# First products of 28 feed-forward tiles moved into the last batch's attention, ternary weights made in the prologue

## What was changed

The ternary weights are made in the prologue in eight units (ScalarE takes the sum of magnitudes and a sign, VectorE scales and rounds), stored as bf16, turned by 16 transposing transfers in the odd pairs from 1 to 31 and stored in turned form in the even pairs, and loaded back as fp32r by GpSimd's queue. The rows of the first two feed-forward chunks are normalised and turned beside pairs 52 to 59 with the machinery of the attention's chunks. The low-rank weights are made beside pair 56 (`LOWP`). Beside pairs 57 to 63 (`UPP` on) four first products run in each, 28 in all; ScalarE's relu of each goes to a scratch in memory (`rsc`). The feed-forward loads these back for its first 28 tiles, squares them on ScalarE instead of VectorE and runs only their second products. VectorE adds all the probabilities in the last batch again, where TensorE had taken a share. Buffers are laid out anew; x2 has three buffers instead of two.

```diff
+LOWP = NPAIR - NP
+UPP = LOWP + 1
+NUP = 4 * (NPAIR - UPP)
+UNIT_AT = (2, 4, 6, 8, 11, 13, 15, 18)
+TURN_P = 1
+UP_PIECES = {0: ((0, 0, 6),), 1: ((0, 6, 9), (1, 0, 3)), 2: ((1, 3, 9),), 3: ((2, 0, 6),), 4: ((2, 6, 9), (3, 0, 3)),
+             5: ((3, 3, 9),)}
 def part_of(P):
-    return (P // 4 + 3, P % 4) if P // 4 + 3 < NC else None
+    return (P // 4 + 3, P % 4) if P // 4 + 3 < NC + 2 else None
...
+        def sync_ternary(e, i):
+            e.wait_ge(s_tern, i + 1)
+            e.dma_start(tna[i], tt[:, i % 2, :]).then_inc(s_tna[i % 2], 16)
+        def sync_turn_ternary(e, v):
+            i, half = divmod(v, 2)
+            e.wait_ge(s_tna[i % 2], 16 * (i // 2 + 1))
+            if v:
+                e.wait_ge(s_tts, 16 * v)
+            e.dma_start_transpose(tu[:], tna[i][:, 1024 * half:1024 * half + 1024]).then_inc(s_tu, 16)
+        def sync_store_up(e, uu):
+            e.wait_ge(s_rb, uu + 1)
+            e.dma_start(rsc[uu], rbs[:, uu % 2, :]).then_inc(s_rbs[uu % 2], 16)
+        def sync_load_up(e, uu):
+            e.wait_ge(s_rbs[uu % 2], 16 * (uu // 2 + 1))
+            if uu >= 4:
+                e.wait_ge(s_sb, uu - 3)
+            else:
+                e.wait_ge(s_sum, 2 * NPAIR - 1)
+            e.dma_start(rbl[:, uu % 4, :], rsc[uu]).then_inc(s_rbl[uu % 4], 16)
...
             for T in range(24):
                 sync_store(e, T)
+                if T - 2 in UNIT_AT:
+                    i = UNIT_AT.index(T - 2)
+                    sync_ternary(e, i)
+                    if i + 2 < 8:
+                        sync_weights(e, i + 2)
...
+                    if d == 3 and 0 <= P - TURN_P < 32:
+                        if (P - TURN_P) % 2 == 0:
+                            sync_turn_ternary(e, (P - TURN_P) // 2)
+                        else:
+                            sync_turned(e, (P - TURN_P) // 2)
...
+                    if P >= UPP and d in (2, 3, 5, 6):
+                        sync_store_up(e, 4 * (P - UPP) + (2, 3, 5, 6).index(d))
...
 # tensor_program, in slot d of pair P
-                    late = 3 * P + 24 >= 24 * B and d < 6
-                    if gg >= 2 and not late:
+                    if gg >= 2:
                         pe_pv(e, gg - 2)
                     pe_score(e, P, k, 1)
                     pe_score(e, P, k + 1, 0)
-                    if late:
-                        pe_pv(e, gg - 2)
...
+                    if P >= UPP and d in UP_PIECES:
+                        for a, n0, n1 in UP_PIECES[d]:
+                            pe_early_up(e, P, a, n0, n1)
+                    if P == LOWP:
+                        if d == 0:
+                            pe_low_rank_u(e)
+                        if 2 <= d < 6:
+                            pe_low_rank_weights(e, d - 2)
+                        if d == 6:
+                            pe_low_rank_v(e)
+                    if d == 7 and P in (LOWP, LOWP + 4):
+                        pe_low_rank(e, (P - LOWP) // 4)
-                    if P > NPAIR - NP and d in TERNARY:
-                        pe_ternary(e, P - (NPAIR - NP) - 1, TERNARY.index(d))
...
 # tensor_program, feed-forward
-                    pe_up(e, n, i)
+                    if 16 * n + i >= NUP:
+                        pe_late_up(e, n, i)
...
 # scalar_program, prologue
+                if T in UNIT_AT:
+                    act_magnitudes(e, UNIT_AT.index(T))
+                if T - 2 in UNIT_AT:
+                    act_ternary(e, UNIT_AT.index(T - 2))
...
 # scalar_program, feed-forward
+                    if uu >= NUP:
+                        e.wait_ge(s_up, uu + 1)
+                        if uu >= NUP + 2:
+                            e.wait_ge(s_sb, uu - 1)
+                        e.activation(rb[:, uu % 2, :], ps[:, 4 + uu % 2, :], ACT.Relu, scale=scf[:, 0, i:i + 1]) \
+                            .then_inc(s_rb, 1)
+                    else:
+                        e.wait_ge(s_rbl[uu % 4], 16 * (uu // 4 + 1))
+                        if uu >= 2:
+                            e.wait_ge(s_hl, uu - 1)
+                        e.activation(sb2[uu % 2][:], rbl[:, uu % 4, :], ACT.Square).then_inc(s_sb, 1)
```

More of the change, by code:

```diff
@@ L126, in build @@
         scp = sbuf(top, "scp", [128, 4, 4])
-        scq = sbuf(top, "scq", [128, 4, 4])
+        mv2 = sbuf(top, "mv2", [128, 4, 2])
+        st62 = sbuf(top, "st62", [128, 4, 6])
+        rs2 = sbuf(top, "rs2", [128, 16])
+        ln2 = sbuf(top, "ln2", [128, 24])
+        with ExitStack() as al:
+            tu = sbuf(al, "tu", [128, 8, 128], BF16)
+        us = sbuf(top, "us", [128, 16, RANK])
+        fba = sbuf(top, "fba", [128, 128])
+        on1 = sbuf(top, "on1", [128, 128])
         eps5, eps6, neglam, gatec = small[:, 0:1], small[:, 1:2], small[:, 2:3], small[:, 3:4]
+        magic = small[:, 4:5]
         dt_ = small[:, 8:16]
@@ L156, in build @@
         wqh = sbuf(g1, "wqh", [128, 4, 3 * E], FR)
         wql = sbuf(g1, "wql", [128, 4, 3 * E], FR)
-        xth = sbuf(g1, "xth", [128, 2, 4, 512], FR)
-        xtl = sbuf(g1, "xtl", [128, 2, 4, 512], FR)
+        xt1 = sbuf(g1, "xt1", [128, 2, 4, 512], FR)
+        with ExitStack() as al:
+            tP = sbuf(al, "tP", [128, 16, E], FR)
+        xt0 = sbuf(g1, "xt0", [128, 2, 4, 512], FR)
         xin = sbuf(g1, "xin", [128, 4, E])
+        with ExitStack() as al:
+            fbm = sbuf(al, "fbm", [128, 8, 128])
+            ut = sbuf(al, "ut", [128, 2, 128])
+            vtl = sbuf(al, "vtl", [128, 4, 128], FR)
@@ L161, in build @@
         stg = sbuf(g1, "stg", [128, 2, 2, 512], FR)
-        vsg = sbuf(g1, "vsg", [128, 2, E])
[L164 to L179, removed]
+        with ExitStack() as al:
+            rbs = sbuf(al, "rbs", [128, 2, 512])
@@ L181, in build @@
+        with ExitStack() as al:
+            prow = sbuf(al, "prow", [128, E])
+            dg = sbuf(al, "dg", [128, 4, 128])
+        vsg = sbuf(g1, "vsg", [128, 2, E])
         with ExitStack() as al:
@@ L184, in build @@
             stp = sbuf(al, "stp", [128, STG, 2, 512], FR)
+        with ExitStack() as al:
+            yh = sbuf(al, "yh", [128, 2, 4, 512], FR)
+            yl = sbuf(al, "yl", [128, 2, 4, 512], FR)
         pr = sbuf(g1, "pr", [128, NPB, 2, 2, 512])
+        with ExitStack() as al:
+            rbl = sbuf(al, "rbl", [128, 4, 512])
+            xn = sbuf(al, "xn", [128, 4, E])
         acc = sbuf(g1, "acc", [128, 2, 2 * S])
+        with ExitStack() as al:
+            hh_ = sbuf(al, "hh_", [128, 3, 512], FR)
+            sb2a = sbuf(al, "sb2a", [128, 512])
+            with ExitStack() as al2:
+                wf0 = sbuf(al2, "wf0", [128, HID])
+            x20 = sbuf(al, "x20", [128, 4, E])
         qst = sbuf(g1, "qst", [128, RING, 2, S], FR)
+        with ExitStack() as al:
+            hl_ = sbuf(al, "hl_", [128, 3, 512], FR)
+            sb2b = sbuf(al, "sb2b", [128, 512])
+            x21 = sbuf(al, "x21", [128, 4, E])
         kst = sbuf(g1, "kst", [128, RING, 2, S], FR)
+        with ExitStack() as al:
+            rb = sbuf(al, "rb", [128, 2, 512])
         vst = sbuf(g1, "vst", [128, RING, 8, 64])
+        with ExitStack() as al:
+            tt = sbuf(al, "tt", [128, 2, HID], BF16)
+        with ExitStack() as al:
+            x22 = sbuf(al, "x22", [128, 4, E])
         woh = sbuf(g1, "woh", [128, 4, E], FR)
+        with ExitStack() as al:
+            wf1 = sbuf(al, "wf1", [128, HID])
+        with ExitStack() as al:
+            fo = sbuf(al, "fo", [128, 4, E])
         wol = sbuf(g1, "wol", [128, 4, E], FR)
@@ L225, in build @@
         s_wf = [sem(f"s_wf{k}") for k in range(2)]
-        s_u, s_fb = sem("s_u"), sem("s_fb")
-        s_x2l = [sem(f"s_x2l{k}") for k in range(2)]
+        s_u, s_fb, s_vr, s_tu, s_tts, s_tPl = (sem(n) for n in ("s_u", "s_fb", "s_vr", "s_tu", "s_tts", "s_tPl"))
+        s_tTl = [sem(f"s_tTl{k}") for k in range(4)]
+        s_tna = [sem(f"s_tna{k}") for k in range(2)]
+        s_rbs = [sem(f"s_rbs{k}") for k in range(2)]
+        s_rbl = [sem(f"s_rbl{k}") for k in range(4)]
+        s_x2l = [sem(f"s_x2l{k}") for k in range(3)]
         s_out = [sem(f"s_out{k}") for k in range(4)]
@@ L304, in gpsimd_program @@
                 e.memset(kst[64 * hh + 32:64 * hh + 64, :, :, :].bitcast(F32), 1.0).then_inc(s_pool, 1)
[L306 to L307 removed]
+            e.wait_ge(s_tts, 16 * 16)
             e.memset(fba[:], 0.0).then_inc(s_pool, 1)
[L309 to L312 removed]
+            e.wait_ge(s_fb, 16 * 8)
+            stored(e, 8 * NC - 2)
+            stored(e, 8 * NC - 1)
+            e.wait_ge(s_qx, 8 * NC)
             for t8 in range(8):
                 e.tensor_scalar(fbm[:, t8, :], fba[:], ind[:, t8:t8 + 1], None, ALU.mult).then_inc(s_fbm, 1)
[L316 to L317 removed]
+            e.wait_ge(s_tile, 24 * B)
+            e.memset(vrep[:], 0.0).then_inc(s_pool, 1)
+            for i in range(4):
+                e.dma_start(tT[:, 4 * i:4 * i + 4, :, :].rearrange("p t k n -> p (t k n)"),
```

(175 more changed lines are left out.)

472 lines of the change are left out of this document (185 added, 287 removed).

## The program it belongs to

```python
# x: (8, 1024, 512)
x = x + attention(layernorm(x))                  # a1 - lam * a2, RMS norm of each head, @ wo
def bitlinear(y, w):                             # w_fc: (2048, 512), w_proj: (512, 2048)
    scale = clip(mean(abs(w), axis=1), 1e-5)
    tern = clip(round(w / scale), -1, 1)
    return y @ (tern * scale[:, None]).T
y = layernorm(x)
h = bitlinear(y, w_fc) + gate * (y @ v.T @ fast_b.T @ u.T)     # rank 16
r = maximum(h, 0)
x = x + bitlinear(r * r, w_proj)
```

## The kernel as it stood

| | |
|---|---|
| time, median of 3 | 3834.18 us (3832.46 to 3834.82) |
| profiled execution: its span | 3832.1 us |
| TensorE busy | 3758.7 us (98%) |
| VectorE busy | 3175.8 us (83%) |
| ScalarE busy | 2822.2 us (74%) |
| moved by DMA | 304.70 MB |
| exponentials L1057 | 2048 of 1030 ns, from about 100 to 2758 us |
| first products L743 | first at 2777.2 us, last at 3820.0 us |
| chain that ended last, by engine | PE 83%, ACT 10%, issue 3%, DVE 3% |

### Profiler output for the unedited kernel

How to read it: one execution, slowest core, us unless ns; L and a number is a source line. 1 busy time by engine, 2 the same in 40 slices (tenths; PEclk the granted TensorE clock), 3 DMA queues, 4 the chain that set the end, 5 groups by cost and what they waited for, 6 DMA issues and landing times.

```text
span 3832.1 us, 57684 instructions
## 1 busy us (share of the span) xinstructions
PE 3758.7 (98%) x21960; PEld 2078.1 (54%) x21960; DVE 3175.8 (83%) x3070; ACT 2822.2 (74%) x3681; POOL 27.3 (1%) x30
## 2 busy tenths in 40 slices
PE   8999999999999999999999999999899999999999
PEld 6344444444444444444444444333388888888887
DVE  5899999999999999999999999999955555555554
ACT  3889889898988989999898898988733333333333
POOL 0000000000000000000000000000100000000000
PEclk9999999999999999999999999999999999999999
DMA  6444444444444444344344334434110101001010
GB/s 194 111 93 95 94 101 94 94 102 92 99 97 97 93 98 100 93 100 97 92 97 100 91 87 99 106 77 98 45 31 23 44 23 34 33 28 39 22 44 22
DMA packets 213108, 304.70 MB, mean 80 GB/s; under 512 B 90352, under 2 KB 110832, under 8 KB 212272
## 3 DMA queue, kind: packets, MB, share of 16 engines
q1 hardware_dynamic: 212656, 300.31, 32.7%
q10 hardware_dynamic: 128, 0.03, 0.0%
HBM read 180.72 MB, written 117.44 MB: 78 GB/s over the span
## 4 chain that ended last, share of the span: by engine, by line
PE 83%; ACT 10%; issue 3%; DVE 3%; DMA 0%; ACTq 0%; SPq 0%; DVEq 0%
PE ps L661 19%; PE ps L636 15%; PE ps L762 12%; PE ps L743 12%; PE ps L572 10%; ACT pr L1057 7%; PE ps L719 5%; PE ps L575 3%; PE ps L685 3%; DVE acc L1405 2%; PE ps L748 2%; ACT xin L1007 1%; ACT rl L1063 1%; PE ps L796 1%; PE ps L544 1%
## 5 line engine op out<-in xcount | busy, mean ns | idle before, releaser
L1057 ACT ACTIVATE pr<-ps 128x1024 f32<-128x1024 f32 x2048 | 1983.6, 1030 | 235.9 <-PE ps L636 229.6
L1405 DVE TENSOR_TENSOR acc<-acc,pr 128x2048 f32<-128x2048 f32 x752 | 1719.4, 2286 | 45.9 <-ACT pr L1057 16.5
L661 PE MATMUL ps<-pr,vst 128*32 128x512 f32 x8192 | 1017.3, 600 | 0.0
L636 PE MATMUL ps<-qst,kst 50*128 50x512 f32 x4096 | 806.0, 461 | 44.2 <-ACT pr L1057 41.9
L636 PEld LDWEIGHTS ps<-qst,kst 50*128 50x128 f32 x4096 | 342.0, 184 | 724.0 <-ACT pr L1057 540.0
L1215 ACT ACTIVATE rb<-ps,scf 128x512 f32<-128x512 f32 x256 | 176.4, 689 | 395.8 <-PE ps L748 395.8
L661 PEld LDWEIGHTS ps<-pr,vst 128*32 128x32 f32 x8192 | 209.0, 109 | 432.6 <-issue 416.4
L1640 DVE TENSOR_TENSOR sb<-rb 128x512 f32<-128x512 f32 x256 | 177.1, 692 | 273.9 <-ACT rb L1215 271.7
L743 PE MATMUL ps<-yh,tT 128*128 128x512 f32 x1024 | 401.6, 392 | 0.0
L762 PE MATMUL ps<-tP,hh_ 128*128 128x512 f32 x1024 | 398.6, 389 | 0.5 <-DVE hl_ L1645 0.5
L743 PE MATMUL ps<-yl,tT 128*128 128x512 f32 x1024 | 398.5, 389 | 0.0
(11 more groups left out here) (171 smaller groups left out, 3447.7 us busy)
## 6 DMA issues: line engine op xcount, KB each, us to landing
qst<-q_scratch SPq DMA_DIRECT2D x128, 256.0 KB, 4.7
kst<-k_scratch SPq DMA_DIRECT2D x128, 256.0 KB, 7.0
q_scratch<-stg SPq DMA_DIRECT2D x112, 256.0 KB
k_scratch<-stg SPq DMA_DIRECT2D x112, 256.0 KB
qst<-q_scratch SPq DMA_DIRECT2D x128, 128.0 KB, 5.1
kst<-k_scratch SPq DMA_DIRECT2D x128, 128.0 KB, 7.7
vst<-v_scratch SPq DMA_DIRECT2D x128, 128.0 KB, 4.7
xr<-in_L_attn_x_dram SPq DMA_DIRECT2D x64, 256.0 KB
```

Source lines behind the costliest of these rows:

```text
L636: ins = e.matmul(ps[:, 2 * c + hh, :], kst[rows, r, j, t * 128:(t + 1) * 128], qst[rows, r, j, c * 512:(c + 1) * 512], start=True, stop=True)
L661: ins = e.matmul(ps[32 * c4:32 * c4 + 32, 4 + j, :], vst[:, r, t, 32 * hh:32 * hh + 32], pr[:, sl, c, hh, :], start=(t == 0), stop=(t == 7 ...
L1057: e.activation(pr[:, sl, c, :, :], ps[:, 2 * c:2 * c + 2, :], ACT.Exp, scale=SCALE).then_inc(s_exp, 1)
L1405: e.tensor_tensor(acc[:, j, :], old, new, ALU.add).then_inc(s_add, 1)
```

## Measured

New time over old: 0.9978, so close to no change.

| | |
|---|---|
| time after, median of 11 | 3824.41 us (3821.69 to 3826.71) |
| time before beside it, median of 11 | 3833.8 us (3831.02 to 3835.28) |
| ratio | 0.9978, 95% interval 0.9969 to 0.9986 |
| profiled execution after: its span | 3822.8 us |
| moved by DMA, before and after | 304.70 MB, 342.45 MB |

The kernel is 0.2% faster: 9 us, where 39 were forecast. The exponentials divide both traces into three parts. The end of the last one is its start plus 1.0 us. This is the row of all exponentials after the change (shortest, median and longest in ns, first and last start in us); before, the same row says 99.3 to 2756.7.

The account below looks back on a forecast made before the run. TensorE was taken to set the end in every stage the change touches. 3834 - 55 - 16 + 14 + 10 + 6 + 2 = 3795 us, range 3772 to 3822.

Parts of the forecast that it names:

- the prologue's overlap: Prologue: 8 MB of weights to load and 4 MB to store, 43 us of transfer against 34 us idle, costs 10 us.
- First products leave the feed-forward: Feed-forward: 28 first products of 9 matmuls at 0.220 us each go, saving 55 us.
- The turnover shrinks by 16 us: Between last probabilities and first product: the 20 us turnover shrinks to last value products and sums, saving 16 us.
- Bubbles from the reloads: Feed-forward: 28 steps have 8 matmuls (1.76 us) to cover two ScalarE passes and a 256 KB reload; 6 us allowed.
- The early products nearly fit: Last-batch pairs: 36 matmuls added in each of seven, like three projection tiles, whose pairs took 40.0 us; within 14 us.
- normalising two more chunks: Pairs 52 to 59: go from about 40.3 to 41.5 us; with low-rank weights in pair 56 and friction, 14 us.
- The transposing transfers cost 2 us: Attention pairs: the 16 transposing transfers have slack there and cost 2 us.
- The strongest way to the other side: Prologue pays all 43 us, transposing transfers 32 us by holding SyncE's queue: 3858 us; chance of slower 0.09.

## Afterwards

### Why the forecast missed by 29 us of 39

**The main cause.** Moving the making of the ternary weights into the prologue delayed the first exponential by 36.0 us, from 99.3 to 135.3 us. This gave back most of the 59.1 us that turnover and feed-forward gained; 13.8 us went in the attention. The step of the forecast that failed is the prologue's overlap: it set 43 us of added transfer against 34 us in which the DMA engines were idle, let that idle time be filled, and took 10 us of delay. The added transfer time was well estimated (39 us measured, 104 busy against 66). But the engines' idle time stayed at 31 us. Each weight load was released by a pass of ScalarE that stood behind its wait for the load before, so the added transfers became links of the prologue's chain (the weight loads are 23% of it) instead of filling gaps, and while they ran they held up the prologue's own transfers.

Of the 36 us the runs account for so much:

| taken away | first exponential | worth |
|---|---|---|
| nothing | 135.3 us | |
| ScalarE's wait for a load ahead of the pass (the sign) that releases the next load: order swapped | 129.1 us | 6.2 us |
| six of eight weight loads, 6.3 MB | 114.7 us | 20.6 us |
| only the waits for these six, with the same bytes still read (into memory) | 127.2 us | 8.1 us |
| the six loads and six stores | 110.2 us | 4.5 us more than the loads |
| the six loads and 21 us of ScalarE's passes | 110.1 us | 4.6 us more than the loads |

The loads with their waits are the largest share. By the run that kept the traffic and took the waits away, it is roughly 12.5 us as traffic, which holds up the next chunk of x (a wait of 12.7 us in that run) and SyncE's own issues (7.0 us for two stores there, otherwise 1.2), and 8.1 us as ScalarE's waits in order; the split is rough, since those transfers also write memory and come closer together. Stores and ScalarE's passes are an eighth each. If the last two add up, about 6 us are left for what no run took away: the first two loads, VectorE's passes and two stores. Each first exponential is read from one execution, and with the prologue left alone it differed by 1.3 us between two kernels.

In the prologue TensorE's clock also fell along with its work: the granted clock was 0.77 from 60 to 100 us, with TensorE busy for 17.9 of 40 us, where before the change it was 0.96 with 34.9 us busy. How much of the 36 us that is was not measured apart.

**First products leave the feed-forward, 55 us less.** Right. Matmuls there still take 400 / 1815 = 0.220 us, and 28 x 9 fewer are 55.5 us.

**The turnover shrinks by 16 us.** Right in mechanism, 2 us too much: from the last exponential to the first feed-forward matmul it was 19.5 us (2757.7 to 2777.2) and is 5.4 us (2807.5 to 2812.9).

**Bubbles from the reloads, 6 us.** Less than half of what they were. 55.5 + 14.1 - 59.1 leaves 10.5 us. And the forecast counted as a cost in the attention, but not as a gain here, that the second chunk's turning and low-rank products left the feed-forward as well: 24 matmuls, 3 to 4 us by an estimate from the rate. So the bubbles are about 14 us. These are the first 60 us of the feed-forward, before and then after (us, PE, PEld, DVE, ACT, POOL busy with counts, clock, DMA share, GB/s):

```profile
2777.20:2837.20 60.00, 58.92 (x265) 47.72 (x264) 31.09 (x55) 22.85 (x39) 0.00 (x0) 1.00 0.06 18
```

```profile
2812.90:2872.90 60.00, 47.87 (x192) 37.68 (x189) 28.23 (x53) 27.83 (x50) 0.00 (x0) 0.89 0.51 157
```

TensorE ran 73 matmuls fewer, 16 us at 0.220 us, with 12.1 us idle and at a granted clock of 0.89, and ScalarE waited 21.8 us for reloads. The first long one stood in SyncE's queue behind a store of the last pairs' rows, which took 5.7 us to land.

**The early products nearly fit, and the attention loses 14 us mostly by normalising two more chunks.** The sum came out (13.8 us), its parts did not. The early products fit: pairs 60 to 63, which have them and no normalising, took 0.7 us more in all than before. They fit because room was made: 144 matmuls of early products came, and 72 turning ternary weights and 64 summing probabilities left (1040 before in these pairs, 1054 after, TensorE busy for 152.6 of 164.8 us and then all the time). With eight of nine matmuls taken out of each early product, pairs 57 to 63 became 11 us longer, not shorter. But normalising costs 0.8 us a pair (pairs 52 to 55 went from 163.4 to 166.7 us), not 1.2 or more: the forecast read its 40.0 us from a stretch of 80 us whose 64 exponentials included ones cut at its ends; by their starts such pairs took 40.85 us. And pair 56, where the low-rank weights are made, is half of the loss: 46.9 us instead of 40.0, with TensorE idle for 3.4 us and its granted clock at 0.93. Of its 6.9 us normalising should be 0.8, and the rest is put down to the low-rank weights, for which with friction the forecast had left some 4 us; no run took them away. That the parts made up 14 us is luck.

**The transposing transfers cost 2 us.** They cost nothing that shows: 16 of them were issued between 193 and 1440 us, each held SyncE's queue for 1.3 to 2.0 us, and pairs 0 to 51 took 2167.6 us, before 2167.7.

**The strongest way to the other side** was the whole 43 us paid in the prologue and 32 us by the transposing transfers. Its first half nearly came true (36 us, though not as transfer time alone), its second not at all.

### What to carry to other kernels

Idle time of the DMA engines is not room for more transfers unless it lies where they would run, and unless no one waits in line behind them; split the stretch and ask whose load is next in the queue before you spend a mean. Work moved ahead of a loop is not hidden when the stretch before the loop is a chain: here it cost 36 us. The same 8 MB beside 56 pairs that keep the engines 0.42 busy might have cost less, which was not tried. An engine that works in order should release the next load before it waits for the present one: two swapped lines gave 6 us.

### What the runs showed of the hardware

- Taking matmuls out of a nearly full TensorE can make a kernel slower. 224 matmuls fewer in seven pairs made the kernel 14 us slower, 11 of them in these pairs (one run); from 2560 to 2600 us TensorE had 5.7 us of idle time instead of 0.3, the granted clock was 0.83 instead of 1.00, and 26 instead of 31 exponentials ran. From 2720 to 2760 us it idled as long with the clock at 1.00, and 32 ran as before. The Trainium skill ("TensorE: Matmul & The Clock Gate", Part 1) says that the gate is set "based on how busy the PE has been recently". The traces agree in so far as, of these two kernels, only the one with the idle time had its clock fall here; the mean over 40 us does not tell where it falls.
- An issue by SyncE is not of fixed length. Two stores of 256 KB mostly took 1.2 us to issue before the change, and up to 6.0 to 7.0 us in the prologue's dense stretch after it, and all that stands behind them waits.
- The same weight loads of 1 MB took 7.5 us to land in the median in the kernel after, and 9.9 us with the order of two passes swapped, which raised the DMA share from 60 to 100 us from 0.77 to 0.88.
